# Masked cross-attention and a lookup-table feed-forward layer on 8 cores: the stacks of the first batch's quads, and the order of the opening

### What does this kernel compute?

```python
def attention(target, source, tm, sm):           # 16 heads of 16, T = S = 512
    q, k, v = Wq @ target + bq, Wk @ source + bk, Wv @ source + bv
    dot = einsum('bhdt,bhds->bhts', q, k) / 4
    mask = tm[..., :, None] * sm[..., None, :]
    dot = mask * dot - (1 - mask) * 1e6
    return einsum('bhts,bhds->bhdt', softmax(dot) * mask, v)

def ffn(x):                                      # 512 -> 1376 -> 512
    lin = lambda x, idx: x @ lut[idx].T          # a weight is one of 16 numbers
    return lin(silu(lin(x, gate_idx)) * lin(x, up_idx), down_idx)

x = x + attention(layernorm(x), ctx, mask, mask) # x, ctx: 16 x 256 x 512 f32
x = x + ffn(layernorm(x))
```

### What does the change do?

The stacks of quads 2 and 3 of the first batch are made on TensorE too, one in each of turns 1 to 4 (FIRST_STACKS), and copied out by ScalarE; the twelve DMAs that made them, and the four that added their masks, are gone. The product of v for the second batch's first half goes from turn 4 to turn 11. VectorE's order in the opening is new: the statistics of x stand ahead of the work on the lookup table, the parts of the table and the mask's columns come later, the unscaling moves into turn 0, and the eight diagonals are made on ScalarE. The mask is loaded from ScalarE's queue, the biases in one load. 28 products of zeros stand ahead of the first projection in place of 32, four more behind the projection of q, four behind the first stack and five behind the second (KEEP). The look-ups begin a turn later. Only the second batch keeps mask rows in DRAM, and tiles change their places in SBUF to make room.

```diff
@@ -52,7 +52,7 @@
 SEL_AT = {"q": (SEL2, SEL1 - 4), "k": (SEL2 - 2, SEL1)}
-WARM = 32
+WARM, KEEP = 28, (0, 4, 4, 5)
 EXTRA = 3
@@ -75,17 +75,18 @@
 FIRST_STEPS = ((8,), (9,), (10, 11), (12, 13), (14, 15))
-NEXT_JOBS = {4: "v", 7: "q", 9: "k", 19: "v", 23: "q", 25: "k"}
+FIRST_STACKS = {1: ("ks", 2), 2: ("qs", 2), 3: ("ks", 3), 4: ("qs", 3)}
+NEXT_JOBS = {7: "q", 9: "k", 11: "v", 19: "v", 23: "q", 25: "k"}
 MAX_TURNS = (5, 13, 21, 29)
-LOOK_TURN = [1 + n * (B * TURNS - 3) // (LOOKS - 1) for n in range(LOOKS)]
+LOOK_TURN = [2 + n * (B * TURNS - 4) // (LOOKS - 1) for n in range(LOOKS)]
...
     stacks = [(name, 0, s) for s in range(2) for name in ("ks", "qs")]
-    return [("mask", 0, 0), ("k", 0, 0), ("q", 0, 0)] + stacks[0:2] + steps + [("max", 0, 0)] + stacks[2:4]
+    return [("k", 0, 0), ("q", 0, 0)] + stacks[0:2] + steps + [("max", 0, 0), ("mask", 0, 0)] + stacks[2:4]
@@ -94,6 +95,9 @@
         made += [("step", b, n) for n in FIRST_STEPS[m]]
+        if m in FIRST_STACKS:
+            name, s = FIRST_STACKS[m]
+            made.append((name, b, s))
     elif m + LEAD < TURNS:
@@ -124,7 +128,7 @@
-    return LOOK_TURN[2 * k - 3] + 1 + t if k > 1 else t
+    return LOOK_TURN[2 * k - 3] + 1 + t if k > 1 else 1 + t
@@ -407,8 +409,10 @@
         low = parts_of(*e)[:, 1, :]
+        if e in HELD:
+            drained(eng, (e[0] + "s", 0, 1))
         eng.wait_ge(hi_rdy, cuts + 1)
-        eng.tensor_tensor(low.bitcast(F32R) if e in FIRST else low, rows_of(*e)[:, 1, :], rows_of(*e)[:, 0, :],
+        eng.tensor_tensor(low.bitcast(F32R) if e[1] == 0 else low, rows_of(*e)[:, 1, :], rows_of(*e)[:, 0, :],
                           ALU.subtract).then_inc(parts_rdy, 1)
@@ -461,20 +465,18 @@
             sp.wait_ge(blank_out, 16)
-            for b in range(B):
-                sp.dma_start(mask_rows[b, 1, :, :].rearrange("(h j) t -> h j t", j=D)[:, 14:16, :],
-                             mz[4:6, :].unsqueeze(1).to_broadcast([2, 2, T])).then_inc(mrow_out, 16)
+            sp.dma_start(mask_rows[1, :, :].rearrange("(h j) t -> h j t", j=D)[:, 14:16, :],
+                         mz[4:6, :].unsqueeze(1).to_broadcast([2, 2, T])).then_inc(mrow_out, 16)
             for side in range(2):
                 for j in range(MASKS):
-                    at = 32 * (2 * side + (QMASK, KMASK)[side][j])
-                    sp.dma_start(mask_rows[:, side, j:2 * D:D, :],
-                                 mz[at:at + B, :].unsqueeze(1).to_broadcast([B, 2, T])).then_inc(mrow_out, 16)
+                    at = 32 * (2 * side + (QMASK, KMASK)[side][j]) + B - 1
+                    sp.dma_start(mask_rows[side, j:2 * D:D, :].unsqueeze(0),
+                                 mz[at:at + 1, :].unsqueeze(1).to_broadcast([1, 2, T])).then_inc(mrow_out, 16)
             for j in range(REPS):
...
             load_rows(1)
-            stack(0, 2, 0)
             sp.wait_ge(hold_done, len(HELD))
@@ -522,15 +524,12 @@
             pool.memset(zero[:, 0, :], 0.0).then_inc(blank_rdy, 1)
-            pool.wait_ge(ones_set, 1)
-            for b in range(B):
-                pool.dma_start(num[b:P:32, 0, :], mask[b, :, :].to_broadcast([4, T])).then_inc(mask_in, 16)
             pool.memset(ident[:], 0.0).then_inc(ident_rdy, 1)
...
             pool.dma_start(mask_sq[:], mask.rearrange("b o (j p) -> (b o j) p", p=P)).then_inc(mask_sq_in, 16)
-            pool.memset(sel, 0.0).then_inc(sel_rdy, 1)
+            pool.memset(sel[:], 0.0).then_inc(sel_rdy, 1)
             pool.wait_ge(sel_rdy, 1)
@@ -569,13 +568,8 @@
             pool.wait_ge(ctx_in, 16)
-            pool.dma_start(mask_rows.rearrange("b s j t -> (b s j) t"), zero[:, 0, :]).then_inc(blank_out, 16)
-            for k in range(5):
-                load_indices(k)
-            pool.wait_ge(mrow_out, 16 * (2 * MASKS + B))
-            for s in (2, 3):
-                spread_mask(pool, 0, s)
-            for k in range(5, FIRST_GROUPS + IDXS):
+            pool.dma_start(mask_rows.rearrange("s j t -> (s j) t"), zero[0:4 * D, 0, :]).then_inc(blank_out, 16)
+            for k in range(FIRST_GROUPS + IDXS):
                 load_indices(k)
@@ -668,9 +661,6 @@
                 act.wait_ge(pv_done, n * 4 + 4)
-                if n == 0:
-                    for s in (2, 3):
-                        act.wait_ge(stack_in[s], NSTACK)
                 wait(act, gathered[p2], before * GATHER)
@@ -686,6 +676,14 @@
+            def make_diagonals():
+
+                act.wait_ge(diag_set, 1)
+                for part in range(2):
+                    for t in range(LQ):
+                        ins = act.activation(diag[:, part, t, :], eye[:], ACT.Copy, scale=lutw[:, part, t:t + 1])
+                ins.then_inc(diag_rdy, 1)
+
             def take_stack(e):
@@ -693,11 +691,13 @@
+            load_weight("k", 0)
+            act.wait_ge(ones_set, 1)
+            for b in range(B):
+                act.dma_start(num[b:P:32, 0, :], mask[b, :, :].to_broadcast([4, T])).then_inc(mask_in, 16)
+            load_weight("q", 0)
+            act.dma_start(b_sb[:], bqk).then_inc(bias_in, 16)
             act.dma_start(lut_b[:, 0, :], lut.to_broadcast([P, LUT])).then_inc(small_in, 16)
-            load_weight("q", 0)
-            load_weight("k", 0)
-            act.dma_start(b_sb[:, 0:2], bq).then_inc(bias_in, 16)
-            act.dma_start(b_sb[:, 2:4], bk).then_inc(bias_in, 16)
             act.wait_ge(half_rdy, 1)
@@ -717,6 +717,9 @@
                                    scale=0.25).then_inc(exp_done, 1)
+                    for e in entries_of(b, m):
+                        if e in BY_ACT:
+                            take_stack(e)
                     for n in looks_at(b, m):
@@ -736,18 +739,19 @@
             take_stack(("ks", 0, 0))
-            make_words(act, 0)
             take_stack(("qs", 0, 0))
-            for k in range(1, 4):
+            for k in range(4):
                 make_words(act, k)
+            make_diagonals()
+            for e in FIRST[-2:]:
+                take_stack(e)
             for e in HELD[:2]:
                 raise_part(e)
-            for e in FIRST[-2:]:
-                take_stack(e)
+            for cuts, e in enumerate(HELD[:2]):
+                copy_high(e, 2 + cuts)
             for k in range(4, FIRST_GROUPS):
...
             act.wait_ge(blank_out, 16)
-            act.wait_ge(mrow_out, 16 * (2 * MASKS + B))
             batches(body)
@@ -900,6 +904,9 @@
                 link(dve.tensor_reduce(pick[:], ident[:].rearrange("p (q a) -> p a q", a=4), X, ALU.add))
+
+            def table_picked():
+
                 link(dve.tensor_tensor(picked[:], lut_b[:, 0, :].rearrange("p (t a) -> p t a", a=4),
@@ -933,11 +940,7 @@
-                for part in range(2):
-                    for t in range(LQ):
-                        ins = dve.tensor_scalar(diag[:, part, t, :], eye[:], lut_q[:, 1 + part, t:t + 1],
-                                                weight[:, 0:1], ALU.mult, ALU.mult)
-                ins.then_inc(diag_rdy, 1)
+                dve.tensor_scalar(lutw[:], lut_q[:, 1:3, :], weight[:, 0:1], None, ALU.mult).then_inc(diag_set, 1)
@@ -951,28 +954,28 @@
+            table_pick()
+            mask_parts()
+            norm_stats(0)
             table_scale()
-            mask_parts()
-            table_pick()
-            norm_stats(0)
-            table_parts()
-            full(("mask", 0, 0))
-            dve.tensor_copy(mcol[:].rearrange("p b j -> p (b j)"), place_of(("mask", 0, 0))[:, 0:B * 4]
-                            ).then_inc(ring_out, 1)
             normalise(0)
-            table_unscale()
-            table_weights()
-            dve.wait_ge(bias_in, 32)
+            dve.wait_ge(bias_in, 16)
             take_rows(0, 0, 0, "k")
...
             cut_low(dve, ("q", 0, 0), 1)
+            table_picked()
+            table_parts()
+            table_weights()
             table_diagonals()
...
             take_max(0, 0)
+            full(("mask", 0, 0))
+            dve.tensor_copy(mcol[:].rearrange("p b j -> p (b j)"), place_of(("mask", 0, 0))[:, 0:B * 4]
+                            ).then_inc(ring_out, 1)
             for e in HELD[:2]:
@@ -1028,6 +1031,8 @@
                                 hot(k, t)
+                    if m == 0 and not last:
+                        table_unscale()
                     if m == 3 and not last:
@@ -1103,6 +1108,7 @@
                     drained(pe, ("v", 0, 0))
+                    pe.wait_ge(diag_rdy, 1)
                 pe.wait_ge(hot_rdy, k + 1)
@@ -1124,8 +1130,8 @@
                 pe.wait_ge(mparts_rdy, 1)
-                pe.wait_ge(parts_rdy, 1 + (name == "q"))
-                pe.wait_ge(hi_out, 1 + (name == "q"))
+                pe.wait_ge(parts_rdy, 1 + (name == "q") + 2 * (s // 2))
+                pe.wait_ge(hi_out, 1 + (name == "q") + 2 * (s // 2))
                 for pair in range(2):
@@ -1146,9 +1152,9 @@
                     s, i = n // QTURNS, n % 4
-                    if n % QTURNS == 0 and by_dma(b, s):
```

(61 more changed lines are left out.)

### Where does the old version spend its time?

How to read it: one execution, slowest core, us unless ns; L and a number is a source line. 1 busy time by engine, 2 the same in 40 slices (tenths; PEclk the granted TensorE clock), 3 DMA queues, 4 the chain that set the end, 5 groups by cost and what they waited for, 6 DMA issues and landing times.

```text
span 322.0 us, 6075 instructions; the slowest of 8 cores (315.4 to 322.0 us)
## 1 busy us (share of the span) xinstructions
PE 283.0 (88%) x2421; PEld 144.9 (45%) x2421; DVE 199.8 (62%) x330; ACT 148.8 (46%) x215; POOL 70.3 (22%) x104
## 2 busy tenths in 40 slices
PE   8648978599988899996999969999899989999895
PEld 3215453343332433331333323323688845888642
DVE  1685899858795697883688947738065470344400
ACT  1016065244886486773779748787611102111100
POOL 7031313031331222536112430015024000000000
PEclk9956999779999999997799989999999999999999
DMA  5541968516379552779666735341121100000000
GB/s 123 158 132 43 320 204 279 182 34 198 93 256 298 174 186 94 253 166 332 198 197 205 241 103 166 143 121 56 50 69 43 58 0 35 33 2 0 2 32 33
DMA packets 22919, 42.74 MB, mean 133 GB/s; under 512 B 4612, under 2 KB 6604, under 8 KB 22892
## 3 DMA queue, kind: packets, MB, share of 16 engines
q1 hardware_dynamic: 16316, 27.81, 26.2%
q0 software_dynamic: 4768, 13.63, 15.1%
q10 hardware_dynamic: 1808, 0.93, 1.2%
HBM read 16.84 MB, written 2.51 MB: 60 GB/s over the span
## 4 chain that ended last, share of the span: by engine, by line
PE 62%; DVE 17%; issue 6%; ACT 5%; DMA 5%; SPq 4%; POOL 0%; DVEq 0%
PE ps_j L1110 12%; PE ps_g L1255 9%; PE ps_u L1255 9%; PE ps_d L1267 9%; PE ps_o L1178 7%; DVE mx L859 5%; PE ps_s L1118 5%; DVE onehot L870 4%; PE ps_t L1118 3%; ACT probs L718 3%; DMA num<-mask 2%; DMA qs<-mt 2%; PE ps_s L1096 2%; PE ps_s L1091 2%; SPq L388 2%
## 5 line engine op out<-in xcount | busy, mean ns | idle before, releaser
L859 DVE TENSOR_REDUCE mx<-ps_s 128x2 f32<-128x1024 f32 x64 | 77.5, 1220 | 32.1 <-PE ps_s L1118 32.0
L1110 PE MATMUL ps_j<-onehot,diag 128*32 128x512 fp8e4 (+1 forms) x1056 | 71.6, 393 | 10.5 <-DVE onehot L870 6.9
L718 ACT ACTIVATE probs<-ps_t 128x1024 f32<-128x1024 f32 x64 | 65.4, 1022 | 30.9 <-PE ps_t L1118 30.0
L870 DVE TENSOR_SCALAR onehot<-spread,bits 128x1024 uint32<-128x1024 uint32 (+1 forms) x66 | 50.6, 773 | 8.1 <-PE ps_j L1110 6.2
L723 ACT ACTIVATE w<-ps_j 128x512 f16<-128x512 f32 (+1 forms) x66 | 39.0, 591 | 23.8 <-PE ps_j L1110 23.1
L1110 PEld LDWEIGHTS ps_j<-onehot,diag 128*32 128x32 f16 x1056 | 23.3, 97 | 46.8 <-issue 17.1
L553 POOL DMA_DIRECT2D idx_sb<-idx x33 | 20.4, 620 | 95.5 <-ACT words L405 95.3
L1178 PE MATMUL ps_o<-probs,vt 128*17 128x512 f32 x256 | 34.0, 605 | 0.3
L1118 PE MATMUL ps_t<-qs,ks 64*128 64x512 f32 x128 | 29.3, 455 | 5.0 <-DMA qs<-mt 2.8
L769 ACT ACTIVATE sil<-ps_g,scales 128x256 f32<-128x256 f32 (+1 forms) x22 | 10.4, 473 | 49.7 <-PE ps_g L1255 49.7
L1255 PE MATMUL ps_g<-xt,w 128*128 128x256 f16 (+1 forms) x264 | 32.4, 273 | 0.9 <-ACT xt L757 0.9
(11 more groups left out here) (135 smaller groups left out, 227.0 us busy)
## 6 DMA issues: line engine op xcount, KB each, us to landing
spread<-words SPq DMA_DIRECT2D x64, 256.0 KB, 4.3
idx_sb<-idx POOLq DMA_DIRECT2D x32, 256.0 KB, 3.8
qs<-qp SPq DMA_DIRECT2D x12, 128.0 KB, 3.8
ks<-kp SPq DMA_DIRECT2D x12, 128.0 KB, 4.3
xn<-x SPq DMA_DIRECT2D x2, 512.0 KB, 5.4
cm<-ctx SPq DMA_DIRECT2D x2, 512.0 KB, 7.1
num<-o_sb SPq DMA_DIRECT2D x32, 32.0 KB
rows<-x POOLq DMA_DIRECT2D x4, 256.0 KB, 2.9
```

The source lines that it names most:

```text
L718: act.activation(probs[:, g % 2, 2 * pp:2 * pp + 2, :], ps_t[:], ACT.Exp, scale=0.25).then_inc(exp_done, 1)
L859: dve.tensor_reduce(mx[:, s % 2, col:16:8], place_of(("step", b, n)), X, ALU.max).then_inc(ring_out, 1)
L870: ins = dve.tensor_scalar(onehot[:, k % 2, t, :, 0:n], half, (3, 1)[t], bits16[:].bitcast(U32), (ALU.logical_shift_left, ALU.logical_shift ...
L1110: ins = pe.matmul(ps_j[Q * g:Q * g + Q, 0:wide], diag[:, part, e, :], ones[:, e // 2:2 * wide:2], start=e == 0, stop=e == LQ - 1)
```

### What were the times without the change?

| | before |
|---|---|
| median of three runs | 322.5 us |
| the profiled execution's own time | 323.8 us |
| its span on the slowest core (core 2) | 322.0 us |
| TensorE busy (PE) | 283.0 us, 88% |
| VectorE busy (DVE) | 199.8 us, 62% |
| ScalarE busy (ACT) | 148.8 us, 46% |
| GpSimd busy (POOL) | 70.3 us, 22% |
| chain of waits: TensorE / VectorE / ScalarE / DMA | 62% / 17% / 5% / 5% |
| maxima on VectorE (mx, L859) | 77.5 us, x64 |
| look-up products (ps_j, L1110) | 71.6 us, x1056 |

### Did it help?

Slower: a run takes 2.1% more time than it did.

The changed kernel takes 329.8 us, the median of four runs from 329.3 to 330.1, against 322.4 us before. The ratio is 1.021 with a 95% interval from 1.014 to 1.028: it is slower, and whether by more than 2% stays open. The prediction had 319.5 us, between 313.5 and 325.

A forecast was written before the change was run, and what follows sets the result against it. The opening up to the first step and turns 0 to 5 (VectorE setting the pace) were taken to matter, with TensorE busy nearly throughout afterwards: 322.5 - 4.5 + 1.5 = 319.5 us, between 313.5 and 325.

The forecast's parts named there:

- its 1.5: Turns 0 to 5: stacks, table unscaling, moved v and kept clock together cost about 1.5 us net.
- The first step comes 4.5 us sooner: Opening: earlier k's rows give some 3 us, full clock from added zeros 1 to 2 us more; about 4.5 us together.
- What the first 70 us save should reach the end: Whole kernel: TensorE is busy nearly throughout after turns 0 to 5, so early savings or losses should reach the end.
- A kept clock saves another 1 us: Turns 0 to 5: a kept TensorE clock saves another 1 us.
- Four stacks cost the chain about 3 us, and the table 1 us: Turns 0 to 5: VectorE stands about 0.7 us at each stack, 3 us in all; table unscaling adds 1 us.
- v costs about 2 us at turn 11: v's product, 3.78 us at low clock, becomes about 2 us at turn 11, where TensorE has no time free.
- The wait for a slot of the ring: Turn 4: v's 3.08 us wait was for a ring slot the last stack now wants, so moving v loses no wait.
- The strongest way to the other side: Low clock holds through added zeros, opening gains only 1.5 us, stacks cost full 5.6 us: about 326 us; slower given 0.07.

The follow-up runs named there:

- the kernel with the opening alone: Changed kernel with stacks of quads 2 and 3 by DMAs, raised copies first, v at turn 4 and old look-ups, all turned back at once: 319.3 us, ratio 0.990.

### Why was the prediction wrong?

The main cause of the slowdown: the new opening is a gain of 3.1 us (alone it gave 319.3 us, against 322.4 before), and four other parts of the change cost 10.5 us on top of it (329.8): the stacks on TensorE, the order of ScalarE's copies ahead of turn 0, v moved to turn 11, and the look-ups that begin a turn later. By the start of its exponentials the changed kernel falls 11.4 us behind the kernel with the opening alone: 1.8 by turn 0, 3.3 in turns 0 to 5, and 6.2, the largest piece, from there to turn 63. That piece is two reschedulings: with the look-ups at their old turns turns 5 to 63 took 3.3 us less, and with v at turn 4 turn 10 to 11 took 2.0 less.

The half clock costs the changed kernel time too: keeping TensorE busy in two idle stretches with products that nobody reads gave 324.6 us, 5.2 less. (In the trace of that run 1.3 us of the lead stand at the first step already, ahead of the added products.) But this isn't shown to be a share of the 10.5 us, since the kernel with the opening alone spent as long at the lower level between 38 and 72 us, 9.6 us in the mean of the cores, and took 319.3 us.

The forecast, 319.5 us, was 10.3 us too low. It had a gain of 4.5 us by turn 0, and the exponentials show 0.2 lost; a gain of 0.5 in turns 0 to 5 (its 1.5 less the 2.0 that it put to v at turn 11), and 2.9 were lost; and 2.0 lost behind them, where it was 4.6.

Point by point:

- "The first step comes 4.5 us sooner": nearly right. It started at 26.75 us in place of 30.75, and the granted clock from 20 to 30 us was 0.93 in place of 0.50. No run separates the added zeros from the new order in this.
- "What the first 70 us save should reach the end": here the prediction failed first. It went from the first step to turn 0 without looking between them. The change also puts ScalarE's copies of two stacks ahead of the raised copies of k's and q's rows, and adds two copies of high parts behind them. Turn 0's exponential came at 47.8 us as before (47.6); core by core it came 10.1 us after the first maxima in place of 5.9. Of these 4.2 us, 0.7 are a later start of the two stacks' products, which now wait until VectorE has taken the maxima, and 1.0 their greater length at a lower clock; both are there in the kernel with the opening alone. The other 2.5 are ScalarE's: with the raised copies ahead of the stacks' copies 1.7 of them were gone, turn 0 started 1.5 us sooner and the kernel took 327.3 us.
- "A kept clock saves another 1 us": the wrong sign. Busy TensorE was expected to hold the clock. The wait for ScalarE left it idle for 3.4 us, and the mean clock of the cores from 46 to 58 us was 0.76 where it had been 1.00. From 58 to 72 us the forecast gain did come, 0.99 in place of 0.80, but over both stretches and the 8 us ahead of them the clock was lower, 0.86 in place of 0.89. By the Trainium skill (TensorE: Matmul & The Clock Gate, Part 1: The HAM clock gate) the throttled state is the default and activity releases the full clock; the traces agree, with 0.50 from 52 to 58 us behind the idle stretch, and 1.00 once it was filled.
- "Four stacks cost the chain about 3 us, and the table 1 us": not confirmed as a size. With the clock held up, turns 0 to 5 took 22.9 us, against 21.4 in the kernel with the opening alone, which has neither stacks nor the late v: 1.5 us more, although v's product, worth 1.3 us in these turns, had left them. With the stacks back on the DMAs and all else as changed the kernel took 326.8 us, at a clock still lower, so that run mixes the two. No run moves the table's unscaling alone. The terms of this part, 3 and 1 less 1.8 for v and 1 for the clock, give 1.2 and not the 1.5 that was added up.
- "v costs about 2 us at turn 11": right, 4.4 us from turn 10 to 11 in place of 2.2. The wait for a slot of the ring stayed in turn 4 with the last stack, as forecast, but it was 1.2 us there and had been 3.1 ahead of v. With v at turn 4 again turns 0 to 5 took 1.3 us more, so the move loses 0.7 us by these two stages; the whole kernel's 327.9 us (327.7 to 331.1) doesn't resolve it.
- The look-ups were left out of the sum, and so put at nothing. Starting one turn later with the same end makes 61 turns for 66 look-ups, with five doubled turns in place of four. At turn 50 the trace shows a doubled turn hold back the next step, then the one-hot words, then TensorE; turns 50 to 52 went from 3.9 to 9.2 us, and as much was paid back from turn 46 to 50. With the old schedule turns 5 to 63 took 3.3 us less and the kernel 327.1 us, 2.7 less.
- The strongest way to the other side gave 326 us by a clock that stays low in the opening and the stacks' full price. A low clock did come, but ahead of turn 0 and in turns 0 to 2, not in the opening, and the look-ups and ScalarE's order were not in that sum either.

The pieces do not add up exactly: undone one by one, the four parts (stacks, order of the copies, v, look-ups) gave back 3.0, 2.5, 1.9 and 2.7 us, 10.1 in all, close to the 10.5 of all at once, but the runs of each spread by 1 to 4 us, and at least the stacks and the raised copies act on the same low clock. What the stacks cost at full clock with every other part as before was not run.

### What carries over to other kernels?

A gain at the head of a pipeline is booked only after following it to the first point where all engines meet: here it was lost 10 us later, in the order of an engine that had looked idle. When work is moved off a stretch where TensorE waits anyway, ask what the clock does in the longer idle time, and what each moved item does to an even schedule: 66 jobs over 61 turns in place of 62 looked like nothing. An idle stretch that can't be removed may be filled with products that nobody reads; what that is worth is measured on the kernel that one means to keep.

### What did the runs show of the hardware?

The half clock followed short idle stretches of TensorE, but not each time. Ahead of the first maxima it stands idle for 2.2 to 2.3 us in both kernels: in the changed one the lower level began behind the start of that stretch on all eight cores (on core 7 at 38.4 us, with two products of a stack at 1.22 us in place of 0.71), in the one before on four of eight, and core 2, with the same 2.26 us, kept the upper level. Behind longer idle stretches it came on every core: 3.2 to 3.4 us ahead of turn 1 in the changed kernel (on core 7 the clock was 0.50 from 52 to 58 us, though TensorE was busy 5.4 of those 6 us), and 3.1 us ahead of v in turn 4 in the one before. With 22 products more in the changed kernel's two stretches (5.1 us of work, at 34.93 and 43.63 us) all eight cores showed a clock of 1.00 from 38 to 72 us, and the kernel took 5.2 us less, by work that is thrown away. Less work lowered the clock: with the stacks' products gone from turns 1 to 4, it was 0.50 on all cores from 52 to 58 us, against a mean of 0.75 with them, and turn 2 to 3 took 11.5 us in place of 7.7, although turns 0 to 5 as a whole took 22.9 in place of 24.7.
